# Rows without neighbours: their mean added by a third matmul of each output row block

## The chip, the cores and the metric

The kernel runs on the 8 NeuronCores of one Trainium2 chip. Each core computes 1024 of the 8192 output rows; no data passes between the cores. The metric is the device time in microseconds of the slowest core. The cores' engines work side by side and wait for each other through semaphores: TensorE (matmuls), VectorE and ScalarE (elementwise work), GpSimd and SyncE (here mostly the issuing of transfers).

## The reference

One layer of a hyperbolic graph attention network over 8192 nodes with 256 features, on `h = max(layernorm(x), 0)`, with the result added to `x`:

```
logx = logmap0(h);  Wx = logx[:, 1:] @ W_gcn
h2   = logmap0(proj(expmap0([0, Wx]))) @ W_att
e    = h2 @ a1 + (h2 @ a2).T
att  = softmax(where(adj > 0, e, -9e15), axis=1)
emb  = proj(elu(att @ h2))
out  = x + expmap0(sigmoid(logmap0(emb)))
```

Within a row of `att`, the term `h2 @ a1` is the same for all neighbours and drops out of the softmax. What is left is a weighted mean of `h2` over the neighbours with the weights `exp(h2 @ a2)`. Each row has about 8 neighbours. A row without any has the same logit everywhere, so its softmax is uniform, and it gets the plain mean of `h2` over all nodes.

## The kernel before, in words

*Main stage.* The 8192 source nodes come in 64 tiles of 128. For each tile the core normalizes the nodes, scales them by their weight into `g` (two half-precision parts) and multiplies them with the tile's 128 x 1024 piece of the adjacency matrix (`tile_a`, lines 758 to 772). The PSUM accumulators gather, for two halves `h` of the features, a 128 x 1024 array: feature by output row. Feature 0 of a node is set up so that its sum is the softmax's denominator, so row 0 of half 0 holds one denominator per output row. Three extra columns (`MEANS`) gather the unweighted sums over all nodes.

*After the last tile.* VectorE sums these three columns (line 1262) and spreads the sums over 128 columns (1265); TensorE multiplies them with the joined weights `wj` into `mean_ps`, the mean times N, on all partitions (`mean`, 783 to 787). Meanwhile ScalarE and VectorE evict the accumulators from PSUM into the SBUF array `agg` (`evict`, lines 578 and 1159), and VectorE copies the mean to `mean_row` with a factor of 1/N (1269).

*Row blocks.* The 1024 output rows are eight blocks `k` of 128. TensorE computes `z = agg[:, rows].T @ wj` in fp32 for each, over two halves, 257 columns wide (`z_rows`, 789 to 801). Column 256 is the block's denominator. In the trace each fp32 matmul stands as two instructions. Five PSUM buffers (`ZBUFS`) hold the blocks; block `k` may start when the buffer of block `k - 5` is free. For each block VectorE

- tests the denominator for zero (`empty_row`, 1165) and adds the test's 0 or 1 to it (`weight_row`, 1169),
- writes `z + test * mean` to SBUF, which fills the rows without neighbours (`fill_row`, 1174), and takes the reciprocal of the denominator (1177);
- ScalarE takes `exp` of the row times the reciprocal (`exp_row`, 584); VectorE clips it to at most 1 and subtracts 1 (`clip_row`, 1182) and combines both branches of elu (`elu_row`, 1186); ScalarE squares the row and sums the squares (`square_row`, 591).

The order on each engine is written out by hand, and each engine works strictly in that order. VectorE's loop is, for each `k`: clip `k`, test `k + 2`, combine `k`, add, fill and reciprocal of `k + 2`. In front of the clips of blocks 6 and 7 stands work for the first batch of four blocks: its scale factor (`tanh_scale`, 1222) and its scaling (`scale_row`, 1230), for which ScalarE's first exponentials of the sigmoid wait (612). ScalarE's loop is exp of `k + 1`, then square of `k`; the logarithms and roots of a batch (598 to 606) follow the batch's last square.

*End.* Behind the square of block 7 come the sigmoid, its norm and the hyperbolic factors, `finish` (1254, 1257) adds the result to `x`, and SyncE stores the rows. A second, exact path for inputs with a wide range of logits follows behind a flag; no instruction of it runs here.

Of the kernel before, what the change touches and what calls it, by code (L numbers as in the profile page):

```python
# [20 lines left out]
ALU = mybir.AluOpType  # L21
ACT = mybir.ActivationFunctionType
AX = mybir.AxisListType
# [26 lines left out]
BANK = 512  # L50
# [20 lines left out]
def after(eng, sem, value):  # L71

    if value > 0:
        eng.wait_ge(sem, value)
# [24 lines left out]
def gnn_kernel(nc, x_nodes, x_rows, adj_a, w_gcn, weights, out):  # L99
    with ExitStack() as ctx:  # L100
# [3 lines left out]
        def sem(name):  # L104
            return ctx.enter_context(nc.semaphore(name))
# [5 lines left out]
        wj = sb("wj", [P, DH, D + 1], F32)  # L111
# [33 lines left out]
        agg = agg_rows.rearrange("p (h k) d -> p h (k d)", h=DH)  # L145


        mean_row = spare[:, 0, :]
        sums_spread = spare[:, 1, :].rearrange("p (h j) -> p h j", h=DH)
# [11 lines left out]
        turn_ps, top_ps, mean_ps = psum[0:3, 7, 0:P], psum[:, 7, P:P + 2], psum[:, 7, 0:D]  # L161


        h32 = g[:, :, :, :].rearrange("p t s d -> p (t s d)").bitcast(F32).rearrange("p (t d) -> p t d", d=D)
# [71 lines left out]
        flag_ready = sem("flag_ready")  # L236
        agg_v = sem("agg_v")
        agg_a = sem("agg_a")
        row_filled = sem("row_filled")
# [223 lines left out]
        def _(act):  # L463
# [114 lines left out]
                    act.activation(dst, src, ACT.Copy, scale=sc[:, 8:9]).then_inc(agg_a, 1)  # L578

            def exp_row(k):  # L580
                act.wait_ge(row_filled, k + 1)
                act.wait_ge(rden_ready, k + 1)
                s = k % RT
                act.activation(exp_rows[:, s, :], elu_rows[:, s, :], ACT.Exp, scale=e8[:, 0, s:s + 1]).then_inc(exp_ready, 1)

            def square_row(k):

# [134 lines left out]
        def _(pe):  # L722
# [97 lines left out]
            with pe.If(is_wide != 0):  # L820
# [11 lines left out]
                for j in range(RT // BRT):  # L832
# [13 lines left out]
                    pe.wait_ge(block_a, j + 1)  # L846
                    pe.wait_ge(block_v, j + 1)
                    for k in range(RT + j * BRT, RT + (j + 1) * BRT):
                        after(pe, row_filled, k - ZBUFS + 1)
                        for h in range(DH):  # L850
                            i = pe.matmul(zp[k % ZBUFS], agg[:, h, (k - RT) * P:(k - RT + 1) * P], wj[:, h, :],
                                          start=(h == 0), stop=(h == DH - 1))
                        i.then_inc(z_ready, 1)

        @block.vector
        def _(dve):
# [299 lines left out]
            def evict(pieces):  # L1156
                dve.wait_ge(top_ready, 1)
                for dst, src in pieces:
                    dve.tensor_scalar(dst, src, sc[:, 8:9], None, ALU.mult).then_inc(agg_v, 1)

            def empty_row(k):

                s, z = k % RT, zp[k % ZBUFS]
                dve.wait_ge(z_ready, k + 1)
                own.go(dve.tensor_scalar(e8[:, 2, s:s + 1], z[:, D:D + 1], 0.0, None, ALU.is_equal))

            def weight_row(k):
                s, z = k % RT, zp[k % ZBUFS]
                own.go(dve.tensor_tensor(e8[:, 3, s:s + 1], z[:, D:D + 1], e8[:, 2, s:s + 1], ALU.add))

            def fill_row(k):
                s, z = k % RT, zp[k % ZBUFS]
                dve.wait_ge(mean_copied, 1)
                dve.scalar_tensor_tensor(out=elu_rows[:, s, :], in0=mean_row, scalar=e8[:, 2, s:s + 1], in1=z[:, 0:D],
                                         op0=ALU.mult, op1=ALU.add).then_inc(row_filled, 1)
                own.settle()
                dve.reciprocal(e8[:, 0, s:s + 1], e8[:, 3, s:s + 1]).then_inc(rden_ready, 1)

            def clip_row(k):
                s = k % RT  # L1180
# [8 lines left out]
            def open_row(k):  # L1189
                empty_row(k)  # L1190
                own.settle()
                weight_row(k)
                fill_row(k)

            def elu_stage(i):

                a, b = BATCHES[i]
                open_row(a)
                open_row(a + 1)
                for k in range(a, b):  # L1200
                    clip_row(k)
                    if k + 2 < b:
                        empty_row(k + 2)
                    own.settle(but=1 if k + 2 < b else 0)
# [58 lines left out]
            own.settle()  # L1263
            for h in range(DH):
                i = dve.tensor_scalar(sums_spread[:, h, :], ones[:, :], sc[:, 20 + h:21 + h], None, ALU.mult)
            i.then_inc(sums_set, 1)
            evict([(agg[:, h, BANK:ROWS_A], acc_a[h][1][:, 0:ROWS_A - BANK]) for h in range(DH)])
            dve.wait_ge(mean_ready, 1)
            dve.tensor_scalar(mean_row, mean_ps, 1.0 / N, None, ALU.mult).then_inc(mean_copied, 1)
            def rows_of(i, work):  # L1270
                for k in range(*BATCHES[i]):
                    work(k)
# [7 lines left out]
                factors(i)  # L1280
                finish(i)

            open_row(0)
            open_row(1)
            for k in range(RT):
                clip_row(k)
                if k + 2 < RT:
                    empty_row(k + 2)
                own.settle(but=1 if k + 2 < RT else 0)
                elu_row(k)  # L1290
                if k + 2 < RT:
                    own.settle()
                    weight_row(k + 2)
                    fill_row(k + 2)
# [122 lines left out]
```

## Time and profile before

| | us |
|---|---|
| three runs | 189.74, 190.48, 190.58 (median 190.48) |
| the profiled execution | 190.32 |
| its span, from the first to the last instruction (core 4) | 189.1 |
| spans of the other cores | 187.2 to 189.1 |
| busy on core 4: TensorE, VectorE, ScalarE | 135.5, 139.2, 114.9 |
| last matmul of the main stage starts | 154.62 |
| row block matmuls | 156.91 to 164.73 |
| square of block 7 starts | 171.21 |

All times within the execution count from the first instruction of the core. A row of the timeline gives the start, the duration, the engine and source line, what is written from what, the shape, the number of merged instructions, and in brackets the idle time ahead and what ended it. PE is TensorE's matmuls, PEld its weight loads, DVE is VectorE, ACT is ScalarE. The start of an instruction to the start of the next one on its engine is often shorter than its duration, as instructions overlap in the pipeline. PEclk is the share of the full TensorE clock that was granted.

### The profile page before, as it was taken

What the parts mean: (1) busy time and instruction counts of PE and PEld (TensorE: products, weight loads), DVE (VectorE), ACT (ScalarE), POOL (GpSimd) and SP (SyncE); (2) the same over time, 40 slices, a digit from 0 to 9 for tenths busy, and PEclk for the clock granted to TensorE, in tenths of its full rate; (3) what the DMA queues carried; (4) which work ended last, traced back from release to release, by engine and by line L of the source; (5) the groups of instructions that cost most, each with busy time, mean ns of one, the idle gap of its engine ahead of it and who ended that gap; (6) DMA issues with size and microseconds to landing.
All of it is one profiled execution on the core that took longest, in us unless ns stands there. A gap on an engine that the chain in (4) does not pass through costs nothing.

```text
span 189.1 us, 4137 instructions; the slowest of 8 cores (187.2 to 189.1 us)
## 1 busy us (share of the span) xinstructions
PE 135.5 (72%) x867; PEld 91.0 (48%) x867; DVE 139.2 (74%) x629; ACT 114.9 (61%) x430; POOL 31.3 (17%) x92
## 2 busy tenths in 40 slices
PE   0039009986999999979579999999999979800000
PEld 0038005654666667646346666666666648600000
DVE  0587994999999899719999999698720127994690
ACT  3198789389889589509959979616000024778810
POOL 1490043005017007000700401101000000000000
PEclk9999955999999999999957999999999999875555
DMA  5999999999999999999999999999350000000033
GB/s 119 356 288 185 169 214 237 195 250 166 167 267 178 134 199 245 210 237 167 181 165 162 172 173 137 163 168 170 55 201 3 0 2 2 3 3 0 2 113 116
DMA packets 12206, 28.24 MB, mean 149 GB/s; under 512 B 528, under 2 KB 2576, under 8 KB 11280
## 3 DMA queue, kind: packets, MB, share of 16 engines
q0 software_dynamic: 8448, 16.78, 58.7%
q1 hardware_dynamic: 3728, 11.14, 18.2%
q14 instruction: 21, 0.17, 0.4%
q8 instruction: 9, 0.15, 0.3%
HBM read 43.65 MB, written 1.05 MB: 236 GB/s over the span
## 4 chain that ended last, share of the span: by engine, by line
PE 35%; DVE 19%; DMA 15%; issue 14%; ACT 8%; another core or an unknown queue 3%; DVEq 1%; POOL 1%; ACTq 0%; POOLq 0%
PE psum L769 16%; DMA ring<-adj_a 12%; PE psum L771 8%; PE psum L770 8%; PE psum L800 3%; DVE ring L907 3%; DVE g L1058 3%; DMA xs<-x_nodes 3%; ACT g L483 2%; DVE st L871 2%; DVE junk_v L898 2%; ACT junk_a L478 1%; DVE xs L1257 1%; ACT junk_a L591 1%
## 5 line engine op out<-in xcount | busy, mean ns | idle before, releaser
L769 PE MATMUL psum<-ring,g 128*128 128x512 bf16 x256 | 100.0, 391 | 15.5 <-DVE g L1058 15.2
L771 PE MATMUL psum<-ring,g 128*128 128x259 bf16 x256 | 71.8, 281 | 0.0
L770 PE MATMUL psum<-ring,g 128*128 128x256 bf16 x256 | 71.5, 279 | 0.0
L771 PEld LDWEIGHTS psum<-ring,g 128*128 128x128 f16 x256 | 25.6, 100 | 32.4 <-issue 3.6
L907 DVE TENSOR_SCALAR ring<-ring,s 128x1024 bf16<-128x1024 bf16 x64 | 30.4, 475 | 10.0 <-DMA ring<-adj_a 10.0
L769 PEld LDWEIGHTS psum<-ring,g 128*128 128x128 f16 x256 | 25.7, 100 | 20.2 <-issue 16.7
L472 ACT ACTIVATE xs<-xs,s 128x256 f32<-128x256 f32 x64 | 31.5, 494 | 6.0 <-DVE s L883 5.9
L1058 DVE SCALAR_TENSOR_TENSOR g<-xs,s,g 128x256 f16<-128x256 f32 x64 | 30.2, 472 | 0.1
L483 ACT ACTIVATE g<-xs,s 128x256 f16<-128x256 f32 x64 | 28.1, 495 | 2.9 <-DVE s L986 2.8
L871 DVE BATCH_NORM_STATS2 st<-xs 128x6 f32<-128x256 f32 x64 | 23.5, 412 | 5.7 <-DMA xs<-x_nodes 5.7
L770 PEld LDWEIGHTS psum<-ring,g 128*128 128x128 f16 x256 | 25.4, 99 | 3.9
L478 ACT ACTIVATE junk_a<-xs 128x255 bf16<-128x255 f32 x64 | 25.6, 401 | 0.0
L898 DVE SCALAR_TENSOR_TENSOR junk_v<-xs,v 128x255 bf16<-128x255 f32 x64 | 23.8, 419 | 0.5 <-DVE sc L1053 0.3
L578 ACT ACTIVATE xs<-psum,sc 128x512 f32<-128x512 f32 (+1 forms) x4 | 2.0, 582 | 22.9 <-PE psum L771 22.9
L429 POOL CAST ring<-s 128x8 bf16<-128x8 f32 x8 | 2.0, 250 | 81.2 <-DVE s L988 81.2
L400 POOL DMA_DIRECT2D ring<-adj_a x16 | 12.5, 785 | 6.1 <-DMA xs<-x_nodes 5.6
L472 ACT ACTIVATION_READ_ACCUMULATOR xs<-xs,s 128x1 f32 x64 | 12.0, 187 | 0.0
L478 ACT ACTIVATION_READ_ACCUMULATOR junk_a<-xs 128x1 f32 x64 | 11.9, 187 | 0.0
L727 PE MATMUL psum<-ring 128*128 128x256 f32 x4 | 2.0, 666 | 12.3 <-DVE ring L1006 12.3
L502 ACT ACTIVATE s<-s 128x8 f32<-128x8 f32 x8 | 1.7, 209 | 14.2 <-DVE s L947 14.2
L1128 DVE TENSOR_REDUCE sc<-psum 3x1 f32<-3x128 f32 x1 | 0.3, 279 | 10.9 <-PE psum L777 10.9
L800 PE MATMUL psum<-wj,xs 128*128 128x257 f32 x32 | 7.8, 407 | 0.0
(145 smaller groups left out, 142.3 us busy)
## 6 DMA issues: line engine op xcount, KB each, us to landing
ring<-adj_a POOLq DMA_DIRECT2D x16, 1024.0 KB, 45.1
xs<-x_nodes SPq DMA_DIRECT2D x7, 1024.0 KB, 10.1
xs<-x_nodes SPq DMA_DIRECT2D x2, 512.0 KB, 6.1
xs<-x_rows SPq DMA_DIRECT2D x1, 1024.0 KB, 5.4
out_rows<-xs SPq DMA_DIRECT2D x3, 256.0 KB, 2.5
ring<-weights SPq DMA_DIRECT2D x1, 384.0 KB, 6.9
ring<-weights SPq DMA_DIRECT2D x1, 256.0 KB, 7.3
out_rows<-xs SPq DMA_DIRECT2D x2, 128.0 KB, 3.2
```

Of the source, the lines that this page charges most:

```text
L400: pool.dma_start(ring[:, slots, 0:ROWS], adj_group(q)).then_inc(adj_loaded[q], 16)
L472: act.activation(h_tile(t), h_tile(t), ACT.Relu, bias=nsum[:, t:t + 1], scale=2.0, accum_out=hs[:, t:t + 1]).then_inc(h_ready, 1)
L478: act.activation(junk_a[:, t % 2, 1:D], h_tile(t)[:, 1:D], ACT.Square, accum_out=ny2[:, t:t + 1]).then_inc(h_squared, 1)
L483: act.activation(g[:, t, 0, :], h_tile(t), ACT.Copy, scale=gr[:, t:t + 1]).then_inc(high_ready, 1)
L769: pe.matmul(acc_a[h][0], lhs, mask[:, ROWS_B:ROWS_B + BANK], **flags)
L770: pe.matmul(acc_b[h], lhs, mask[:, 0:ROWS_B], **flags)
L771: i = pe.matmul(acc_a[h][1], lhs, mask[:, ROWS_B + BANK:ROWS + MEANS], **flags)
L800: i = pe.matmul(zp[k % ZBUFS], agg[:, h, rows], wj[:, h, :], start=(h == 0), stop=(h == DH - 1))
L871: stats.go(dve.bn_stats(st[:, t, :], h_tile(t)))
L898: dve.scalar_tensor_tensor(out=junk_v[:, t % 2, 1:D], in0=h_tile(t)[:, 1:D], scalar=1.0, in1=v[:, 1:D], op0=ALU.mult, op1=ALU.mult, accum_ ...
L907: dve.tensor_scalar(edges, edges, 0.0, beta[:, t:t + 1], ALU.is_gt, ALU.mult).then_inc(mask_ready, 1)
L1058: dve.scalar_tensor_tensor(out=g[:, t, 1, :], in0=h_tile(t), scalar=gr[:, t:t + 1], in1=g[:, t, 0, :], op0=ALU.mult, op1=ALU.subtract).the ...
```

## The change

The fill of the rows without neighbours moves from VectorE to TensorE. VectorE writes one row of 1024 flags, `empties`: 1 where the denominator (row 0 of `agg`, or of the accumulator in PSUM) is zero. It does so in three pieces, ahead of the row blocks. The mean's matmul takes the sums as a stationary operand of one column, so that `mean_ps` is one partition, now with all 257 columns; it is copied to SBUF without the factor 1/N. In column 256 it holds N. `z_rows` gets a third matmul per block, of one partition: the flags of 128 rows times the mean row, added in PSUM. For a row without neighbours that gives N times the mean and a denominator of N, and the division yields the mean; for all others it adds zero. VectorE's test, add and fill go; the reciprocal, the exp and the combine read `z` from PSUM, and a PSUM buffer is free after the combine instead of the fill. Semaphore `row_filled` goes, `empties_set` is new.

```diff
@@ mean, z_rows (TensorE)
-                    i = pe.matmul(mean_ps, sums_spread[:, h, :], wj[:, h, 0:D], start=(h == 0), stop=(h == DH - 1))
+                    i = pe.matmul(mean_ps, sc[:, 20 + h:21 + h], wj[:, h, :], start=(h == 0), stop=(h == DH - 1))
...
                 if k == 3:
                     pe.wait_ge(agg_v, 2)
+                    pe.wait_ge(empties_set, 2)
...
-                after(pe, row_filled, k - ZBUFS + 1)
+                after(pe, elu_ready, k - ZBUFS + 1)
                 rows = slice(k * P, (k + 1) * P)
                 for h in range(DH):
-                    i = pe.matmul(zp[k % ZBUFS], agg[:, h, rows], wj[:, h, :], start=(h == 0), stop=(h == DH - 1))
-                i.then_inc(z_ready, 1)
+                    pe.matmul(zp[k % ZBUFS], agg[:, h, rows], wj[:, h, :], start=(h == 0), stop=False)
+                if k == 0:
+                    pe.wait_ge(mean_copied, 1)
+                if k * P in (0, BANK, ROWS_A):
+                    pe.wait_ge(empties_set, (0, BANK, ROWS_A).index(k * P) + 1)
+                pe.matmul(zp[k % ZBUFS], empties[0:1, rows], mean_row[0:1, :], start=False, stop=True).then_inc(z_ready, 1)
@@ exp_row (ScalarE)
-                act.wait_ge(row_filled, k + 1)
+                act.wait_ge(z_ready, k + 1)
                 act.wait_ge(rden_ready, k + 1)
                 s = k % RT
-                act.activation(exp_rows[:, s, :], elu_rows[:, s, :], ACT.Exp, scale=e8[:, 0, s:s + 1]).then_inc(exp_ready, 1)
+                act.activation(exp_rows[:, s, :], zp[k % ZBUFS][:, 0:D], ACT.Exp, scale=e8[:, 0, s:s + 1]).then_inc(exp_ready, 1)
@@ rows (VectorE)
-            def empty_row(k):
+            def weight_row(k):
 
                 s, z = k % RT, zp[k % ZBUFS]
                 dve.wait_ge(z_ready, k + 1)
-                own.go(dve.tensor_scalar(e8[:, 2, s:s + 1], z[:, D:D + 1], 0.0, None, ALU.is_equal))
-
-            def weight_row(k):
-                s, z = k % RT, zp[k % ZBUFS]
-                own.go(dve.tensor_tensor(e8[:, 3, s:s + 1], z[:, D:D + 1], e8[:, 2, s:s + 1], ALU.add))
-
-            def fill_row(k):
-                s, z = k % RT, zp[k % ZBUFS]
-                dve.wait_ge(mean_copied, 1)
-                dve.scalar_tensor_tensor(out=elu_rows[:, s, :], in0=mean_row, scalar=e8[:, 2, s:s + 1], in1=z[:, 0:D],
-                                         op0=ALU.mult, op1=ALU.add).then_inc(row_filled, 1)
-                own.settle()
-                dve.reciprocal(e8[:, 0, s:s + 1], e8[:, 3, s:s + 1]).then_inc(rden_ready, 1)
+                dve.reciprocal(e8[:, 0, s:s + 1], z[:, D:D + 1]).then_inc(rden_ready, 1)
...
-                dve.scalar_tensor_tensor(out=elu_rows[:, s, :], in0=elu_rows[:, s, :], scalar=e8[:, 0, s:s + 1],
+                dve.wait_ge(rden_ready, k + 1)
+                dve.scalar_tensor_tensor(out=elu_rows[:, s, :], in0=zp[k % ZBUFS][:, 0:D], scalar=e8[:, 0, s:s + 1],
                                          in1=exp_rows[:, s, :], op0=ALU.mult, op1=ALU.max).then_inc(elu_ready, 1)
@@ head (VectorE)
-                own.go(dve.tensor_reduce(sc[:, 20 + h:21 + h], acc_a[h][1][:, ROWS_A - BANK:], AX.X, ALU.add))
-            own.settle()
-            for h in range(DH):
-                i = dve.tensor_scalar(sums_spread[:, h, :], ones[:, :], sc[:, 20 + h:21 + h], None, ALU.mult)
-            i.then_inc(sums_set, 1)
+                ins = dve.tensor_reduce(sc[:, 20 + h:21 + h], acc_a[h][1][:, ROWS_A - BANK:], AX.X, ALU.add)
+            ins.then_inc(sums_set, 1)
             evict([(agg[:, h, BANK:ROWS_A], acc_a[h][1][:, 0:ROWS_A - BANK]) for h in range(DH)])
+
+            def empty(first, width, den):
+                dve.tensor_scalar(empties[0:1, first:first + width], den, 0.0, None, ALU.is_equal).then_inc(empties_set, 1)
+
+            dve.wait_ge(agg_a, 1)
+            empty(0, BANK, agg[0:1, 0, 0:BANK])
             dve.wait_ge(mean_ready, 1)
-            dve.tensor_scalar(mean_row, mean_ps, 1.0 / N, None, ALU.mult).then_inc(mean_copied, 1)
+            dve.tensor_copy(mean_row[0:1, :], mean_ps).then_inc(mean_copied, 1)
+            empty(BANK, ROWS_A - BANK, acc_a[0][1][0:1, 0:ROWS_A - BANK])
+            dve.wait_ge(agg_a, DH + 1)
+            empty(ROWS_A, ROWS_B, agg[0:1, 0, ROWS_A:ROWS])
@@ row loop (VectorE)
                 clip_row(k)
-                if k + 2 < RT:
-                    empty_row(k + 2)
-                own.settle(but=1 if k + 2 < RT else 0)
+                own.settle()
                 elu_row(k)
                 if k + 2 < RT:
-                    own.settle()
                     weight_row(k + 2)
-                    fill_row(k + 2)
```

## Rows read from the trace of the kernel before

**Rows 1.** The head of the page: span of the slowest core.

```profile
span 189.1 us, 4137 instructions; the slowest of 8 cores (187.2 to 189.1 us)
```

**Rows 2.** Stretches of core 4: length, busy times, granted clock, DMA share, GB/s.

```profile
161.00:163.00 2.00, 2.00 (x10) 1.67 (x9) 1.93 (x11) 1.69 (x6) 0.00 (x0) 0.81 0.00 0
```

**Rows 3.** Waits of VectorE in 155 to 190 us: total, times, longest.

```profile
DVE e L1165 <- PE psum L800: 0.4, 1, 0.4
```

**Rows 4.** Timeline, one period of the row loop on VectorE and ScalarE.

```profile
161.13 0.27 DVE L1182 TENSOR_SCALAR xs<-xs 128x256 f32<-128x256 f32 x1
...
161.50 0.48 DVE L1186 SCALAR_TENSOR_TENSOR xs<-xs,e 128x256 f32<-128x256 f32 x1
161.91 0.15 DVE L1169 TENSOR_TENSOR e<-psum,e 128x1 f32<-128x1 f32 x1
...
162.08 0.41 ACT L591 ACTIVATE junk_a<-xs 128x255 bf16<-128x255 f32 x1 [0.27 <-DVE xs L1186]
162.36 0.15 DVE L1177 RECIPROCAL e<-e 128x1 f32<-128x1 f32 x1
...
162.44 0.28 DVE L1182 TENSOR_SCALAR xs<-xs 128x256 f32<-128x256 f32 x1
162.61 0.51 ACT L584 ACTIVATE xs<-xs,e 128x256 f32<-128x256 f32 x1
```

**Rows 5.** Timeline, from the last reciprocal to the last square.

```profile
167.94 0.15 DVE L1177 RECIPROCAL e<-e 128x1 f32<-128x1 f32 x1
168.02 0.14 DVE L1222 SCALAR_TENSOR_TENSOR e<-e 128x4 f32<-128x4 f32 x1
...
169.39 0.29 DVE L1182 TENSOR_SCALAR xs<-xs 128x256 f32<-128x256 f32 x1
...
169.78 0.49 DVE L1186 SCALAR_TENSOR_TENSOR xs<-xs,e 128x256 f32<-128x256 f32 x1
...
171.21 0.41 ACT L591 ACTIVATE junk_a<-xs 128x255 bf16<-128x255 f32 x1 [0.18 <-DVE xs L1186]
```

**Rows 6.** Timeline, from the main stage to the first row block.

```profile
155.00 0.23 DVE L1262 TENSOR_REDUCE sc<-psum 128x1 f32<-128x3 f32 x2 [1.36 <-PE psum L771]
155.05 1.27 ACT L578 ACTIVATE xs<-psum,sc 128x512 f32<-128x512 f32 x2 [22.89 <-PE psum L771]
155.34 0.48 DVE L1265 TENSOR_SCALAR xs<-ones,sc 128x128 f32<-128x128 f32 x2
155.97 1.10 PE L786 MATMUL psum<-wj,xs 128*128 128x256 f32 x4 [1.07 <-DVE xs L1265]
156.91 7.82 PE L800 MATMUL psum<-wj,xs 128*128 128x257 f32 x32
157.18 0.42 DVE L1269 TENSOR_SCALAR xs<-psum 128x256 f32<-128x256 f32 x1 [0.57 <-PE psum L786]
158.05 0.16 DVE L1165 TENSOR_SCALAR e<-psum 128x1 f32<-128x1 f32 x1 [0.44 <-PE psum L800]
```

**Rows 7.** Row matmuls of core 6: duration in ns, first and last start.

```profile
L800 PE MATMUL psum<-wj,xs x32: 377/379/383, 156.1 to 162.8; 128*128 128x257 f32 x32
```

**Rows 8.** Timeline, a matmul of 3 partitions between full ones.

```profile
152.46 0.27 PE L771 MATMUL psum<-ring,g 128*128 128x259 bf16 x1
152.67 0.29 PEld L781 LDWEIGHTS psum<-sc,ones 3*128 3x128 f32 x2 [0.21 <-issue]
152.67 0.38 PE L781 MATMUL psum<-sc,ones 3*128 3x2 f32 x2
...
152.98 0.39 PE L769 MATMUL psum<-ring,g 128*128 128x512 bf16 x1
```

**Rows 9.** Timeline, the same with 128 partitions.

```profile
79.88 0.27 PE L771 MATMUL psum<-ring,g 128*128 128x259 bf16 x1
...
79.99 0.28 PE L756 MATMUL psum<-sc,ones 128*128 128x2 f32 x2
...
80.13 0.38 PE L769 MATMUL psum<-ring,g 128*128 128x512 bf16 x1
```

More of the change, by code:

```diff
@@ L145, in gnn_kernel @@
         agg = agg_rows.rearrange("p (h k) d -> p h (k d)", h=DH)
-        mean_row = spare[:, 0, :]
-        sums_spread = spare[:, 1, :].rearrange("p (h j) -> p h j", h=DH)
+        empties = spare[:, 0:RT // 2, :].rearrange("p k d -> p (k d)")
+        mean_row = spare[:, RT // 2:RT // 2 + 2, :].rearrange("p k d -> p (k d)")[:, 0:D + 1]
         psum = ctx.enter_context(nc.psum_tensor("psum", [P, 8, BANK], F32))
@@ L160, in gnn_kernel @@
         scale_ps, bound_sums = psum[:, 7, 0:1], psum[:, 7, 0:2]
-        turn_ps, top_ps, mean_ps = psum[0:3, 7, 0:P], psum[:, 7, P:P + 2], psum[:, 7, 0:D]
+        turn_ps, top_ps, mean_ps = psum[0:3, 7, 0:P], psum[:, 7, P:P + 2], psum[0:1, 7, 0:D + 1]
         h32 = g[:, :, :, :].rearrange("p t s d -> p (t s d)").bitcast(F32).rearrange("p (t d) -> p t d", d=D)
@@ L238, in gnn_kernel @@
         agg_a = sem("agg_a")
-        row_filled = sem("row_filled")
+        empties_set = sem("empties_set")
         sums_set = sem("sums_set")
@@ L848, in _ @@
                     for k in range(RT + j * BRT, RT + (j + 1) * BRT):
-                        after(pe, row_filled, k - ZBUFS + 1)
+                        after(pe, elu_ready, k - ZBUFS + 1)
                         for h in range(DH):
@@ L1185, in elu_row @@
                 s = k % RT
-                dve.scalar_tensor_tensor(out=elu_rows[:, s, :], in0=elu_rows[:, s, :], scalar=e8[:, 0, s:s + 1],
+                dve.wait_ge(rden_ready, k + 1)
+                dve.scalar_tensor_tensor(out=elu_rows[:, s, :], in0=zp[k % ZBUFS][:, 0:D], scalar=e8[:, 0, s:s + 1],
                                          in1=exp_rows[:, s, :], op0=ALU.mult, op1=ALU.max).then_inc(elu_ready, 1)
-            def open_row(k):
-                empty_row(k)
-                own.settle()
-                weight_row(k)
-                fill_row(k)
             def elu_stage(i):
                 a, b = BATCHES[i]
-                open_row(a)
-                open_row(a + 1)
+                weight_row(a)
+                weight_row(a + 1)
                 for k in range(a, b):
                     clip_row(k)
-                    if k + 2 < b:
-                        empty_row(k + 2)
-                    own.settle(but=1 if k + 2 < b else 0)
+                    own.settle()
                     elu_row(k)
                     if k + 2 < b:
-                        own.settle()
                         weight_row(k + 2)
-                        fill_row(k + 2)
             def elu_norm(i):
@@ L1261, in _ @@
             for h in range(DH):
-                own.go(dve.tensor_reduce(sc[:, 20 + h:21 + h], acc_a[h][1][:, ROWS_A - BANK:], AX.X, ALU.add))
-            own.settle()
-            for h in range(DH):
-                i = dve.tensor_scalar(sums_spread[:, h, :], ones[:, :], sc[:, 20 + h:21 + h], None, ALU.mult)
-            i.then_inc(sums_set, 1)
+                ins = dve.tensor_reduce(sc[:, 20 + h:21 + h], acc_a[h][1][:, ROWS_A - BANK:], AX.X, ALU.add)
+            ins.then_inc(sums_set, 1)
             evict([(agg[:, h, BANK:ROWS_A], acc_a[h][1][:, 0:ROWS_A - BANK]) for h in range(DH)])
+            def empty(first, width, den):
+                dve.tensor_scalar(empties[0:1, first:first + width], den, 0.0, None, ALU.is_equal).then_inc(empties_set, 1)
+            dve.wait_ge(agg_a, 1)
+            empty(0, BANK, agg[0:1, 0, 0:BANK])
             dve.wait_ge(mean_ready, 1)
-            dve.tensor_scalar(mean_row, mean_ps, 1.0 / N, None, ALU.mult).then_inc(mean_copied, 1)
+            dve.tensor_copy(mean_row[0:1, :], mean_ps).then_inc(mean_copied, 1)
+            empty(BANK, ROWS_A - BANK, acc_a[0][1][0:1, 0:ROWS_A - BANK])
+            dve.wait_ge(agg_a, DH + 1)
+            empty(ROWS_A, ROWS_B, agg[0:1, 0, ROWS_A:ROWS])
             def rows_of(i, work):
@@ L1281, in work_rows @@
                 finish(i)
-            open_row(0)
-            open_row(1)
+            weight_row(0)
+            weight_row(1)
             for k in range(RT):
                 clip_row(k)
-                if k + 2 < RT:
-                    empty_row(k + 2)
-                own.settle(but=1 if k + 2 < RT else 0)
+                own.settle()
                 elu_row(k)
                 if k + 2 < RT:
-                    own.settle()
                     weight_row(k + 2)
-                    fill_row(k + 2)
                 if k == HALF:
```

## The prediction

> **What bounds the kernel now.** The page's slices were read first: TensorE is full until some 155 us and idle after 165 us, and the edited code lies between, so I went straight to the stretch 155 to 172 us of core 4, the slowest core, with a span of 189.1 us [rows 1]. The waits of VectorE in that stretch come next: VectorE waited for an output-row matmul once, for 0.4 us, and for none of the other seven row blocks [rows 3]. So TensorE runs ahead and the row loop is VectorE's. The timeline shows its period: from one clip to the next 162.44 - 161.13 = 1.31 us [rows 4], in which VectorE clips, tests, combines, adds, fills and takes the reciprocal without a gap. The reader is to see that no matmul ends last there. TensorE's own pace stands in the row matmuls of core 6, which keep one pace throughout: first start 156.1, last 162.8, so 6.7 us over 31 steps = 0.216 us each [rows 7]; a row block is four of them, 0.865 us, well under 1.31.
>
> What the row loop hands on: the eighth reciprocal at 167.94, the scale factor of the first four rows 0.08 us behind it, then their scaling, then the clip of row 6 at 169.39 and at 171.21 the square of row 7 [rows 5]. From there to the last store ScalarE and VectorE alternate on work that the diff doesn't touch; it moves with that square.
>
> **The change, part by part.** *Head.* Removed: the two spreads of the sums (start 155.34, end 155.82). The mean's matmul started 0.15 us behind that end, at 155.97; it now waits only for the two reductions, which end at 155.23, so it starts at about 155.38 and its last result is there 1.10 us later, at 156.48 [rows 6]. It keeps four TensorE instructions; their one stationary column I cost like 128 (bounds: 0.1 us sooner; 0.3 later if it stalls like the narrow matmul below). The first row block then waits for ScalarE's two evictions, which end at 155.05 + 1.27 = 156.32, so its first matmul starts at 156.40 instead of 156.91 [rows 6], and four steps put its last start + 0.216 at 157.26.
>
> VectorE's part of the head: the test of 512 denominators (from SBUF, one partition) follows its evictions at about 156.1 and is hidden by the mean's matmul. The copy of the mean starts 0.11 us after it as before, at 156.59, and takes 0.42 [rows 6], so it is done at 157.01, before TensorE asks for it at 157.26. The new waits of TensorE therefore cost nothing; if they did, all eight row blocks are queued behind, at one for one. The other two tests (256 elements each, at most 0.42 us like the copy) end by 157.8, before the first row block is ready. ScalarE's third eviction, on which the last test waits, follows at 156.32 with half the elements of one that took 0.6, so it is over by 156.9.
>
> *VectorE's row.* Removed per row: test, add and fill. What stays: clip to combine 0.39 (169.39 to 169.78, nothing between) [rows 5], combine to next 0.41, reciprocal to clip 0.08 [rows 4]: 0.88 us for 1.31. Combine now reads PSUM, as the removed fill did; I cost that at nothing. The PSUM buffers now come free at the combine instead of the fill, for the row block five later, whose matmuls start over 3 us behind it: nothing. If VectorE alone set the pace, the eight rows would lose some 3 us.
>
> *TensorE's row.* Added: a third fp32 matmul per row block, one partition high and 257 columns wide, that is two more instructions: 6 x 0.216 = 1.30 us by streaming alone. The trace has no matmul one partition high, but one three partitions high, in fp32, 2 columns wide, between full ones [rows 8]. From the start of the matmul ahead to the start of the one behind it takes 152.98 - 152.46 = 0.52 us, and its weight load doesn't begin until 0.21 us after the matmul ahead began. The same with 128 partitions, also fp32 and 2 columns, takes 80.13 - 79.88 = 0.25 us [rows 9]. The excursion to the small height and back costs 0.27 us more. The profile puts the 0.21 down to issue, not to a semaphore. Of the 0.31 from start to return, 0.12 lies between the two instructions and is covered by the first one's 0.216 us of streaming here; what stays is 0.10 on the way in, about 0.17 on the way out. I take 0.26 per row block, bounds 0 (only three-high stalls, or it is paid once) and 0.41 (0.52 less the 0.11 of an ordinary step: nothing of the excursion is covered). Period: 1.30 + 0.26 = 1.56 us, bounds 1.30 and 1.71.
>
> The Trainium skill, "TensorEngine Tiling (Array Packing)", Key Properties, says that going from one tiling mode to another drains the engine. By that rule the stall comes at each of the sixteen changes of height, which agrees with the 0.10 and 0.17 us of the trace and gives the 1.56; read as a peculiarity of that one spot, the row would give 1.30, the second rival below.
>
> *The sum.* First reciprocal: 157.26 + 0.10 + 2 x 0.216 for the last stream, and as before some 0.27 from there to VectorE: 158.05, the time at which the first test started before [rows 6]. The eighth: 158.05 + 7 x 1.56 = 168.95, where it was 167.94 [rows 5]: 1.0 us later. TensorE now ends last in each row. The wait decides also because of what is queued behind it: on VectorE the eighth reciprocal stands ahead of the first batch's scale factor, the scaling of four rows, and the clips of rows 6 and 7, so these and ScalarE's sigmoid of the first batch stand until it comes, and the whole tail shifts by 1.0. That is made against the profiled execution's own 190.32 us (span 189.1 [rows 1] and 1.2 around it): 191.3; the median of the runs shown is 0.16 above it, so 191.5.
>
> **The rivals.**
> *The clock.* Core 4's granted clock is down at 0.81 in 161 to 163 us, between its two levels (1.2 and 2.4 GHz), some 4 us into the row matmuls [rows 2]; core 6's matmuls of 0.216 us show the upper one [rows 7]. That costs nothing while VectorE sets the pace. With TensorE setting it, streaming is 1.30 / 0.81 = 1.60 and the period 1.86 for the five to six row blocks behind 160 us: 1.7 us more, total +2.7, time 193.2. For it: it is there on the slowest core, and this stage gets longer. Against: one execution, not all cores, and a stalling engine works less.
>
> *No stall.* Period 1.30, the first reciprocal at 157.96, the eighth at 157.96 + 9.08 = 167.04, 0.9 us sooner than before: 189.6. The point from which it decides: 7 periods must fit between 158.05 and 167.94, so a period under 1.41 makes the kernel faster, over it slower.
>
> *Faster.* The third matmul lies beside its neighbours. Then TensorE runs at 0.865 and the loop between VectorE and ScalarE decides: exp 0.51 and 0.10 to the clip, 0.39 to the combine, 0.58 to the square, 0.53 to the exp of two rows on [rows 4] make 2.11 us for two rows, 1.06 each. Eighth reciprocal 158.05 + 7 x 1.06 = 165.5, 2.5 us sooner: 188.0. The Trainium skill, "TensorE: Matmul & The Clock Gate", Part 3, lets small matmuls in different strips of the array run side by side. Against it here: the neighbours cover all strips, and the small matmul of [rows 8] overlapped nothing.
>
> *Dearer excursion.* Period 1.71: 158.2 + 12.0 = 170.2, +2.2, time 192.7; with a full fp32 weight load uncovered each way, still more.
>
> **How the numbers follow.** Forecast (stall 0.26, clock 1.00 where it counts) 0.44; clock 0.21; no stall 0.18; beside 0.07; dearer 0.10. The likeliest gives 191.5. A measurement of this kernel tells 0.5%, 0.95 us, from no change: under 189.53 is faster, over 191.43 slower. Faster: 0.07 and a third of the no-stall case, 0.13. Slower: the clock and dearer cases, 0.31, and a little over half of the forecast, which lies on the bound, 0.24: 0.55. Same: the rest, 0.32. The range for 8 in 10 runs from the no-stall case, 189.5, to the clock case, 193.3.
>
> **What would show it.** Row matmuls in groups of four and two with two gaps per group, and 1.5 to 1.6 us from group to group; VectorE waiting on TensorE at nearly every reciprocal; the first exp at about 158.3 instead of 159.1; the eighth reciprocal near 169. Weight loads of the small matmuls that begin under the matmul ahead would prove the stall wrong; a period near 1.06 set by exp and square would prove the whole bound wrong.

## The result, and the profile after

Five runs of each kernel on the same chip: the kernel before took 189.97 us, the changed kernel 191.89 us (medians). The ratio is 1.0101, with a 95% interval of 1.0073 to 1.013: 1.92 us slower, between 1.4 and 2.5. 191.5 had been forecast, with slower as the likeliest sign. The total came out close; how it is made up did not, as the sections below show.

The profiled execution of the changed kernel took 193.17 us, the longest of its five and 1.57 more than its span. The page shows the slowest core, core 6; its head and the busy times are these:

```profile
span 191.6 us, 4120 instructions; the slowest of 8 cores (186.4 to 191.6 us)
...
PE 140.6 (73%) x867; PEld 92.0 (48%) x883; DVE 135.9 (71%) x606; ACT 114.8 (60%) x430; POOL 31.3 (16%) x92
```

The span alone misleads. This core came out of its main stage 1.47 us later than core 4 of before did: its two reductions start at 156.47, those of before at 155.00 [rows 6]. The main stage is the same in both kernels, and its end scatters by several microseconds between the cores of one execution (151.3 to 156.5 here). So from here on every time is counted from the start of those reductions on its own core. Counted so, the eight reciprocals lie within 0.04 us of each other on the eight cores, and a hundredth is worth reading.

The head and the first row blocks on the timeline of core 6 (start, duration, engine, line, operation, then the idle time before it and what ended that):

```profile
156.47 0.23 DVE L1246 TENSOR_REDUCE sc<-psum 128x1 f32<-128x3 f32 x2 [1.36 <-PE psum L771]
...
156.84 1.03 PE L786 MATMUL psum<-wj,sc 128*1 128x257 f32 x4 [0.48 <-DVE sc L1246]
...
157.98 0.41 DVE L1256 COPY xs<-psum 1x257 f32<-1x257 f32 x1 [0.17 <-PE psum L786]
...
158.06 1.11 PE L801 MATMUL psum<-wj,xs 128*128 128x257 f32 x4 [0.20 <-issue]
...
159.10 0.29 PEld L806 LDWEIGHTS psum<-xs 1*128 1x128 f32 x2 [0.33 <-issue]
159.10 0.70 PE L806 MATMUL psum<-xs 1*128 1x257 f32 x2
...
159.73 1.14 PE L801 MATMUL psum<-wj,xs 128*128 128x257 f32 x4
159.91 0.17 DVE L1170 RECIPROCAL e<-psum 128x1 f32<-128x1 f32 x1 [0.98 <-PE psum L806]
...
161.42 1.14 PE L801 MATMUL psum<-wj,xs 128*128 128x257 f32 x4
162.49 0.29 PEld L806 LDWEIGHTS psum<-xs 1*128 1x128 f32 x2 [0.33 <-issue]
162.49 0.70 PE L806 MATMUL psum<-xs 1*128 1x257 f32 x2
```

L801 is the four full-height matmuls of a row block, L806 the added one, two instructions one partition high. From one group of four to the next is 161.42 - 159.73 = 1.69 us. Six steps of 0.216 [rows 7] would be 1.30; so each trip to the small height and back costs 0.39. Between two full matmuls a weight load begins together with the matmul ahead of it. That of the small pair begins 0.31 behind the start of the matmul ahead (158.79 to 159.10), with 0.33 idle put down to issue.

The merged rows hide where the 0.39 lies. Read in narrow windows, the same core shows single instructions: the last full matmul ahead of the first small pair, the second small one, and the second full one behind it.

```profile
158.79 0.38 PE L801 MATMUL psum<-wj,xs 128*128 128x257 f32 x1
...
159.42 0.38 PE L806 MATMUL psum<-xs 1*128 1x257 f32 x1
...
160.05 0.38 PE L801 MATMUL psum<-wj,xs 128*128 128x257 f32 x1
```

With the starts at 159.10 and 159.73 from above, four steps in a row take 0.31, 0.32, 0.31 and 0.32 instead of 0.216: from full to small, from the first small one to the second, from small to full, and from the first full one to the second. So each of the two changes of height costs about 0.09 in the step across it and 0.105 in the step behind it (from the unrounded starts).

VectorE now stands behind that. Its waits on the same core in 155 to 190 us (total, times, longest):

```profile
DVE e L1170 <- PE psum L806: 5.9, 8, 1.5
```

Eight reciprocals, eight waits for the small matmul, where before there was one wait in the whole stretch [rows 3]. The end of the row stage, answering [rows 5]:

```profile
171.75 0.17 DVE L1170 RECIPROCAL e<-psum 128x1 f32<-128x1 f32 x1 [0.51 <-PE psum L806]
171.93 0.16 DVE L1206 SCALAR_TENSOR_TENSOR e<-e 128x4 f32<-128x4 f32 x1
...
173.32 0.29 DVE L1175 TENSOR_SCALAR xs<-xs 128x256 f32<-128x256 f32 x1
...
173.78 0.48 DVE L1180 SCALAR_TENSOR_TENSOR xs<-psum,e,xs 128x256 f32<-128x256 f32 x1 [0.17 <-DVE xs L1175]
...
175.27 0.41 ACT L591 ACTIVATE junk_a<-xs 128x255 bf16<-128x255 f32 x1 [0.32 <-DVE xs L1180]
```

The eighth reciprocal comes 15.28 us behind the reductions; before it came at 12.94 (167.94 - 155.00). That is about 2.3 us, not the 1.0 of the forecast. The clip and the combine of a row are 0.46 apart instead of 0.39, and the scale factor starts 0.18 behind the reciprocal instead of 0.08.

The clock did not enter. The stretches of core 6 (length, busy times and counts by engine, granted clock, DMA share, GB/s):

```profile
160.00:165.00 5.00, 5.00 (x19) 2.84 (x19) 1.92 (x8) 2.39 (x7) 0.00 (x0) 1.00 0.01 2
165.00:170.00 5.00, 5.00 (x19) 2.84 (x19) 2.62 (x9) 3.40 (x12) 0.00 (x0) 1.00 0.03 7
```

The granted clock is at the upper of its two levels through the row loop here, where [rows 2] showed 0.81 on core 4 before. The cores that show less in 165 to 170 us (core 5 has 0.86) had run out of matmuls part way through.

One table gathers what the kernels of this study did behind the main stage, in us from the start of the two reductions; columns two to four are the same on all eight cores within 0.06, the last is the median of the eight cores:

| kernel | first reciprocal | eighth reciprocal | end of VectorE's last instruction on data | from there to the end of the span |
|---|---|---|---|---|
| before | 3.87 | 12.94 | 29.18 | 4.91 |
| changed | 3.41 | 15.25 | 31.75 | 3.50 |
| e1: 128 partitions | 3.22 | 12.39 | 28.85 | 3.48 |
| e2: no third matmul | 2.88 | 11.01 | 27.41 | 3.28 |
| e3: pairs of rows | 3.40 | 13.89 | 30.38 | 3.84 |
| e4: bf16, 128 partitions | 3.54 | 11.52 | 27.88 | 3.66 |
| e5: 64 partitions | 3.41 | 15.26 | 31.79 | 3.99 |
| e6: bf16, 1 partition | 3.18 | 12.89 | 29.42 | 3.73 |
| e7: changed, VectorE padded | 3.41 | 15.25 | 31.74 | 4.88 |
| e8: before, VectorE padded | 3.87 | 12.94 | 29.17 | 3.55 |
| e9: e4 with one wait less | 3.53 | 11.38 | 27.94 | 3.44 |

The changed kernel is 2.57 us later at the end of VectorE's work, and gets 1.4 back behind it. That give-back was in no step of the forecast.

### The profile page after: what moved, and what is told of

It is laid out like the page before. It is cut to its first block, busy times and chain, and to the rows that moved or that the text cites. A ratio compares the mean times of both kernels' runs of the same rounds, so it can differ in the third digit from the quotient of the medians.

```text
span 191.6 us, 4120 instructions; the slowest of 8 cores (186.4 to 191.6 us)
## 1 busy us (share of the span) xinstructions
PE 140.6 (73%) x867; PEld 92.0 (48%) x883; DVE 135.9 (71%) x606; ACT 114.8 (60%) x430; POOL 31.3 (16%) x92
## 4 chain that ended last, share of the span: by engine, by line
PE 38%; DVE 18%; DMA 16%; issue 14%; ACT 7%; another core or an unknown queue 3%; DVEq 1%; POOL 0%; ACTq 0%; POOLq 0%
PE psum L769 14%; DMA ring<-adj_a 12%; PE psum L770 8%; PE psum L771 8%; PE psum L801 4%; DMA xs<-x_nodes 4%; DVE ring L912 3%; DVE g L1063 3%; PE psum L806 3%; ACT g L483 2%; DVE st L876 2%; DVE junk_v L903 2%; ACT junk_a L478 1%; DVE xs L1241 1%
## 5 line engine op out<-in xcount | busy, mean ns | idle before, releaser
L769 PE MATMUL psum<-ring,g 128*128 128x512 bf16 x240 | 93.9, 391 | 15.7 <-DVE g L1063 15.5
L801 PE MATMUL psum<-wj,xs 128*128 128x257 f32 x32 | 9.1, 405 | 0.2 <-issue 0.2
```

The source lines that it names most:

```text
L769: pe.matmul(acc_a[h][0], lhs, mask[:, ROWS_B:ROWS_B + BANK], **flags)
```

## The experiments

**e1: the same matmul, 128 partitions high.** GpSimd clears the flags and the mean's rows once, in the main stage; 127 partitions add zeros.

```diff
+ pool.wait_ge(low_ready, XRING)
+ pool.memset(spare[:, 0:RT // 2 + 2, :], 0.0).then_inc(zeros_set, 1)
...
- pe.matmul(zp[k % ZBUFS], empties[0:1, rows], mean_row[0:1, :], start=False, stop=True)
+ pe.matmul(zp[k % ZBUFS], empties[0:P, rows], mean_row[0:P, :], start=False, stop=True)
```

> The small matmul reads all 128 partitions instead of 1: GpSimd has set the 127 others of the flags and of the mean row to zero during the main stage. The same two fp32 instructions per row block, the same columns; only the height changes. All stretches are counted from the first reduction behind the main stage; the eighth reciprocal starts at 12.94 us in the kernel before and at 15.26 in the changed one, and VectorE's last instruction ends at 29.18 and 31.76. Theory (each change of height stalls TensorE, 0.20 us in and 0.20 out): the period falls from 1.69 to 6 x 0.216 = 1.30 us, the eighth reciprocal comes at about 12.3, the last instruction ends at 28.8; time within 0.5% of before. Rival (the stall comes with any third matmul, by its other source or its accumulation): period 1.69, last end 31.76, time as the changed kernel's.

Measured: 189.28 us against 190.46 for the kernel before (ratio 0.9953, 0.9924 to 0.9981). TensorE on the timeline of core 4:

```profile
160.57 0.60 PE L810 MATMUL psum<-xs 128*128 128x257 f32 x2
161.00 1.03 PE L805 MATMUL psum<-wj,xs 128*128 128x257 f32 x4
161.87 0.59 PE L810 MATMUL psum<-xs 128*128 128x257 f32 x2
162.30 1.03 PE L805 MATMUL psum<-wj,xs 128*128 128x257 f32 x4
```

Period 1.30 us, six steps of 0.216: four in 0.87 and two in 0.43, with nothing between. The same number of instructions and columns, more rows in each, and 0.39 us less per row block. The whole excess of 1.69 over 1.30 belongs to the height. Against the kernel before, VectorE's work ends only 0.3 us sooner; the other 1.4 us that the profile shows lie behind that work and have another cause (e7 and e8).

**e3: half as many changes of height.** Two row blocks share one trip: full k, small k, small k+1, full k+1.

```diff
- for k in range(RT):
-     z_rows(k)
+ for k in range(0, RT, 2):
+     z_pair(k)      # z_full(k, True); z_small(k, False); z_small(k + 1, True); z_full(k + 1, False)
```

> The small matmuls of two row blocks stand together: full k, small k, small k+1 (which opens its buffer), full k+1. The same instructions, half as many changes of height. Theory (the stall is paid per change of height): 12 x 0.216 + 0.40 = 2.99 us for two row blocks, 1.50 each, eighth reciprocal 1.55 us sooner than the changed kernel's, at 13.7, last end 30.2. Rival (it is paid per small matmul, whatever stands beside it): 1.69, 15.26, 31.76.

Measured: 190.9 us (one execution). TensorE, core 4:

```profile
158.83 1.13 PE L812 MATMUL psum<-xs 1*128 1x257 f32 x4
159.89 2.00 PE L803 MATMUL psum<-wj,xs 128*128 128x257 f32 x8
161.82 1.13 PE L812 MATMUL psum<-xs 1*128 1x257 f32 x4
```

161.82 - 158.83 = 2.99 us for two rows, where twelve steps are 2.59: again 0.40 over, but once for two rows. The cost is per change of height, not per small matmul: two small matmuls with their weight loads still stand there for two rows, and a price on each of them would have left 0.40 per row.

**e5: 64 partitions high.** As e1, with `P // 2` in place of `P`.

> As the run with 128 partitions, but the small matmul reads 64: one of them the flags and the mean row, 63 zeros. Theory (TensorE stalls whenever the height in use changes, also between 128 and 64): period 1.69 us, eighth reciprocal at 15.1 from the first reduction, last end 31.6. Rival (the stall belongs to the 32-row height alone, or shrinks with the height): period between 1.30 and 1.5, eighth reciprocal 12.4 to 13.8, last end 28.9 to 30.3.

Measured: 192.67 us (one execution). TensorE, core 4:

```profile
159.12 0.70 PE L810 MATMUL psum<-xs 64*128 64x257 f32 x2
159.74 1.14 PE L805 MATMUL psum<-wj,xs 128*128 128x257 f32 x4
160.81 0.70 PE L810 MATMUL psum<-xs 64*128 64x257 f32 x2
```

160.81 - 159.12 = 1.69, the period of the changed kernel. The stall does not shrink as the matmul grows towards full height; half height pays the whole of it.

**e6: one partition high, in bf16.** The flags in bf16 and the mean as a bf16 part and the bf16 rest, so two small matmuls of one instruction each in place of one of two.

```diff
- pe.matmul(zp[k % ZBUFS], empties[0:1, rows], mean_row[0:1, :], start=False, stop=True)
+ pe.matmul(zp[k % ZBUFS], empties[0:1, rows], mean_high[0:1, :], start=False, stop=False)
+ pe.matmul(zp[k % ZBUFS], empties[0:1, rows], mean_low[0:1, :], start=False, stop=True)
```

> As the bf16 run, but one partition high. Theory (0.20 us in and 0.20 out whatever the type): period 4 x 0.216 + 2 x 0.108 + 0.40 = 1.48 us, eighth reciprocal at 13.9, last end 30.4. Rival (the stall is made of fp32 weight loads, so bf16 nearly escapes it): period 1.1 to 1.2, eighth reciprocal 11.5 to 12, last end 28.

Measured: 190.26 us (one execution). TensorE and its weight loads, core 4:

```profile
161.83 0.28 PE L807 MATMUL psum<-xs 1*128 1x257 bf16 x1
...
161.95 0.27 PE L808 MATMUL psum<-xs 1*128 1x257 bf16 x1
162.15 0.73 PEld L802 LDWEIGHTS psum<-wj,xs 128*128 128x128 f32 x4 [0.21 <-issue]
...
163.21 0.09 PEld L807 LDWEIGHTS psum<-xs 1*128 1x128 bf16 x1 [0.33 <-issue]
163.22 0.28 PE L807 MATMUL psum<-xs 1*128 1x257 bf16 x1
```

Period 163.22 - 161.83 = 1.39. Streaming is 0.865 + 2 x 0.11 (the bf16 pace, below) = 1.08, so the stall is some 0.30. The group of four up to the small pair takes 163.22 - 162.15 = 1.07 as in the changed kernel. The step back from small to full is 162.15 - 161.95 = 0.20, which is 0.09 over the bf16 pace of 0.11, and behind the fp32 pair it was 0.31, also 0.09 over 0.216. So a change of height is no cheaper when a bf16 matmul is left. The 0.10 that is saved lies between the two small instructions: 161.95 - 161.83 = 0.12, which is 0.01 over the pace, where the fp32 pair took 0.32. The step behind a change is dear when the matmul that is entered is fp32. Neither theory had this; the one without a difference by type expected 1.48, the other 1.1 to 1.2.

**e2: no third matmul at all.** The kernel's own test writes the larger of the denominator and a tiny constant instead of the flag.

> The third matmul is left out, so rows without neighbours don't get the mean (their denominator is only kept from zero, by a maximum in place of each flag test). VectorE's and ScalarE's row loop is that of the changed kernel. Theory (TensorE alone costs the time, the row loop is lighter as forecast): period 1.06 to 1.10 us, set by the round of exp, clip, combine and square; first reciprocal at 2.75, eighth at 10.3, last end at 26.8. Rival (reading PSUM and the new waits keep VectorE near its old pace): period about 1.3, eighth reciprocal 11.9, last end 28.4.

Measured: 188.19 us (one execution). The reciprocals of core 4 follow each other by 0.92 to 1.22 us, and by 1.84 at the last, where ScalarE's logarithms of the first four rows stand in the way; the last end is 27.41, between the two theories (26.8 and 28.4). This is the loop of VectorE and ScalarE by itself. It prices the third matmul of the changed kernel at 31.75 - 27.41 = 4.3 us, of which e1 takes back 2.9 by height alone (31.75 - 28.85).

**e4: 128 partitions high and in bf16.** e1 and e6 together, to bring TensorE under that loop.

```diff
+ pe.matmul(zp[k % ZBUFS], empties[0:P, rows], mean_high[0:P, :], start=False, stop=False)
+ pe.matmul(zp[k % ZBUFS], empties[0:P, rows], mean_low[0:P, :], start=False, stop=True)
```

> Flags in bf16 and the mean row as two bf16 parts (high and rest), all 128 partitions high with zeros below: two bf16 instructions per row block at half the fp32 streaming, no change of height. TensorE's period is 4 x 0.216 + 2 x 0.108 = 1.08 us, that of the loop between VectorE and ScalarE about the same. The second part of the mean makes the first row block some 0.3 us later than without it. Theory: first reciprocal 3.2, eighth 10.8, last end 27.3, 1.9 us under the kernel before; time about 188.3 to 188.8, ratio 0.990 to 0.994. Rival (a change of type stalls like a change of height): period 1.48, last end 30.0, slower than before.

Measured: 187.9 us against 190.46 (ratio 0.9874, 0.983 to 0.9918), 2.4 us faster than the kernel before. TensorE, core 4:

```profile
159.81 0.27 PE L811 MATMUL psum<-xs 128*128 128x257 bf16 x1
159.92 0.27 PE L812 MATMUL psum<-xs 128*128 128x257 bf16 x1
160.03 1.03 PE L806 MATMUL psum<-wj,xs 128*128 128x257 f32 x4
160.90 0.27 PE L811 MATMUL psum<-xs 128*128 128x257 bf16 x1
```

The two added instructions take 0.11 us each, and a row block 160.90 - 159.81 = 1.09. VectorE's waits in 155 to 170 us on the same core say that the bound has left TensorE:

```profile
DVE xs L1186 <- DVE xs L1181: 1.4, 8, 0.2
DVE e L1176 <- PE psum L812: 1.1, 2, 0.6
```

Two reciprocals wait for a matmul, the first two, and six do not. This is the version that beats both kernels; by the profiles 1.3 us of that lie in the row stage (29.18 against 27.88) and 1.25 behind VectorE's work. It came out 0.6 us later at the end than expected (27.88, not 27.3).

**e9: one wait less.** The 1.4 us of the row above are eight times 0.17: VectorE's combine waits for its own clip. In before the two stood 0.39 apart with no such idle time [rows 5], now 0.46. Ahead of the combine the changed code waits twice, for the clip and for the reciprocal, and the second is already passed (the clip's order sees to it). e9 is e4 without it, with 16 instructions that are never run added to VectorE's program to keep its length.

```diff
- dve.wait_ge(rden_ready, k + 1)
```

> The bf16 run at full height, without VectorE's wait for the reciprocal in front of the combine (ScalarE's exp, on which the clip waits, has waited for the same one); 16 instructions that never run keep VectorE's program as long as in the bf16 run. Theory (the second wait in front of the combine costs 0.07 us a row: clip to combine is 0.46 us with both waits and was 0.39 in the kernel before): clip to combine 0.39, the last two rows 0.14 us sooner, the other rows held by TensorE's 1.09 us; last end 27.7 instead of 27.88; time ratio 0.983 to 0.990. Rival (the 0.46 comes from reading PSUM or from the settled clip): clip to combine stays 0.46, last end 27.88.

Measured: 187.82 us against 190.65 (ratio 0.9886, 0.9841 to 0.9931), the same as e4 by time. VectorE, core 4, in the row loop and at the end:

```profile
160.35 0.29 DVE L1181 TENSOR_SCALAR xs<-xs 128x256 f32<-128x256 f32 x1
...
160.75 0.48 DVE L1185 SCALAR_TENSOR_TENSOR xs<-psum,e,xs 128x256 f32<-128x256 f32 x1
...
178.56 0.17 DVE L1243 SCALAR_TENSOR_TENSOR xs<-e,xs 128x4 f32<-128x4 f32 x1
178.96 1.67 DVE L1246 SCALAR_TENSOR_TENSOR xs<-xs,e 128x255 f32<-128x255 f32 x4 [0.23 <-issue]
```

The step is back at 0.40, so the second wait costs 0.07 each time. The gain is kept almost to the end: L1243, the last but one, starts 25.86 us behind the reductions (178.56 - 152.70) and in e4 26.13. Then VectorE stands idle for 0.23 us with nothing but issue in front of it, on all eight cores, and the last end is 27.94, 0.06 later than in e4. No other kernel of this study has a gap at that place. What the instruction waited for the trace does not say.

**e7 and e8: the length of VectorE's program.** In before, VectorE's last end-of-program instruction ends 1.0 to 1.7 us behind the last one of every other engine, on all cores (on core 0, 4.88 us behind its last work, the others 3.41); in the changed kernel it ends together with them. What the change does to VectorE's program besides its work is that it gets 78 instructions shorter. e7 puts 78 into the changed kernel, e8 puts 50 into the kernel before, in a branch that is entered for other inputs only, so that nothing more is executed.

```diff
+ for _ in range(78):        # e8: 50
+     dve.memset(tmp[:, 0:1], 0.0)
```

> The changed kernel with 78 instructions that never run in VectorE's second path, so that VectorE's program is as long as that of the kernel before. In the kernel before, VectorE's last instruction ends the span 1.0 to 1.6 us behind the other engines' last ones, on each core looked at; in the changed kernel and its variants it ends with them. Theory (the place of VectorE's last instructions in its program decides that, the row stage has no part in it): the last VectorE result still ends at 31.76, but the span's end moves 1.0 to 1.6 us away from it; time 0.5 to 0.8% over the changed kernel's. Rival (it is chance, or hangs on the row stage): nothing moves.

> The kernel before with 50 instructions that never run in VectorE's second path, so that VectorE's program ends at the same place within a block of 128 instructions as the changed kernel's. Theory: VectorE's last instruction ends with the other engines', the last result stays at 29.18 from the first reduction, the time falls by 1.0 to 1.6 us, ratio 0.992 to 0.995. Rival: nothing moves, ratio 1.000.

Measured: e7 192.46 us against 190.23 (ratio 1.0152, 1.0041 to 1.0262); e8 189.51 against the same (0.9959, 0.9922 to 0.9997). By time alone e7 is not told apart from the changed kernel (1.0073 to 1.013); the profiles decide. The last VectorE work on core 4 and the span, first before, then e8, the changed kernel, and e7:

```profile
core 4 of [0, 1, 2, 3, 4, 5, 6, 7], span 189.1 us
...
182.53 1.66 DVE L1257 SCALAR_TENSOR_TENSOR xs<-xs,e 128x255 f32<-128x255 f32 x4
```

```profile
core 4 of [0, 1, 2, 3, 4, 5, 6, 7], span 187.3 us
...
181.74 1.66 DVE L1257 SCALAR_TENSOR_TENSOR xs<-xs,e 128x255 f32<-128x255 f32 x4
```

```profile
core 4 of [0, 1, 2, 3, 4, 5, 6, 7], span 188.9 us
...
183.80 1.66 DVE L1241 SCALAR_TENSOR_TENSOR xs<-xs,e 128x255 f32<-128x255 f32 x4
```

```profile
core 4 of [0, 1, 2, 3, 4, 5, 6, 7], span 189.0 us
...
182.67 1.66 DVE L1241 SCALAR_TENSOR_TENSOR xs<-xs,e 128x255 f32<-128x255 f32 x4
```

From the end of that row to the end of the span: 4.9 us before, 3.9 in e8, 3.4 changed, 4.6 in e7. Over eight cores the medians are 4.91, 3.55, 3.50 and 4.88, and up to VectorE's last end each padded kernel is its own unpadded one to 0.01 us. Padding takes the 1.4 us away from the one kernel and gives it back to the other. So it goes with the length of VectorE's program, and not with anything the changed code does. It is not longer-is-slower: the padded kernel before is the longer and the faster. The kept traces show what goes with it. Behind the last work, four packets of 8 KB start on the queue that brings instructions, on each of the eight cores, in before and in e7; in every other kernel of this study there are three. And in those two kernels VectorE's last instruction comes 2.3 to 2.7 us behind the one ahead of it, in the others 0.6 to 1.6 (2.3 on one core of e5). I take it that VectorE waits there for its last instructions, and that this depends on where the end of the program falls. That is argued: the trace does not say which engine a packet is for, and no run moved the end step by step.

## Why the prediction came out close, and where it failed

**The bound.** It held that the row loop belonged to VectorE and would pass to TensorE, with a wait at nearly every reciprocal. The trace has eight of eight. The rival in which the third matmul lies beside its neighbours is refuted: each small weight load begins only 0.31 us behind the start of the matmul ahead, when its 0.216 of streaming are over.

**The stall.** The mechanism was the right one, and its kind is shown: e1 takes it away by height alone, e3 halves it by halving the changes. The Trainium skill, "TensorEngine Tiling (Array Packing)", Key Properties, says that a change of tiling mode drains the engine. By that rule a matmul of 64 partitions between full ones stalls TensorE too, and e5 measures the 1.69 us of the changed kernel; the trace agrees.

The size was wrong. The term of 0.26 us per row block measured 0.39, next to the upper bound of 0.41 and to the period of the "dearer excursion" rival (1.69 against 1.71), which was given a chance of 0.10. The single starts name the parts. The step into the small height was right: 0.10 forecast, 0.09 measured. The way out was put at 0.17 and measures 0.09: in [rows 8] the whole step had been taken, without the 0.11 that an ordinary step takes in [rows 9]. What failed is the part held "covered": in [rows 8] the unrounded starts of the two instructions of the small matmul lie 0.13 apart, in [rows 9] 0.03, and that extra 0.10 was expected to vanish under the first one's 0.216 of streaming. It did not; the step takes 0.32. The same 0.105 comes once more on the return, between the first two full instructions. [rows 8] could not show that, as the matmul behind the return is bf16 there, and e6 shows that a bf16 one does not pay it. So 0.10 + 0.17 stands against 0.09 + 0.105 + 0.09 + 0.105. Seven periods at 1.69 instead of 1.56 are 0.93 us.

**The head.** The forecast had the first reciprocal 3.05 us behind the reductions; core 6 has 3.44. The mean's own steps were right: matmul 0.37 behind (0.38 forecast), copy at 1.51 (1.59). The first row block, though, starts at 1.59 instead of 1.40. What holds it is ScalarE's second eviction, as the forecast had it, and that ends at 1.31 as forecast; but from there to the first matmul 0.08 was allowed and 0.25 to 0.28 passed. In the trace TensorE's wait for the eviction is over 0.04 behind its end, a second wait, long passed, follows another 0.11 behind (0.14 on core 6), then the weight load, then the matmul. e2 has one wait more at this place, for a flag test that ends at 1.32, and starts at 152.89 - 151.22 = 1.67, 0.11 later than the changed kernel on the same core; there the profile names the eviction:

```profile
152.89 1.32 PE L803 MATMUL psum<-wj,xs 128*128 128x257 f32 x5 [0.27 <-ACT xs L578]
```

In the kernel before, the mean's matmul was still running when these waits were over, so they cost nothing. The mean's one stationary column, for which a bound of 0.3 had been named, shows no cost: its four steps take 0.22 each. Of the rest of the 0.39, 0.08 is the first step of the block (0.29 instead of 0.216) and 0.10 the dear step inside the small pair. TensorE's new waits, for the mean and the flags, cost nothing, as forecast.

**The tail.** "It moves with that square" held but for 0.26 us, of which the rows name 0.24: the second wait ahead of the combine in the two rows behind the eighth reciprocal (2 x 0.07), and a scale factor 0.10 later (e4, with the same code there, has it 0.08 behind the reciprocal as before; why is open). The step counted what stays of VectorE's row by durations and left out that a wait that is already passed has a price. With this the row stage is reconciled: 0.39 + 0.93 + 0.26 = 1.58 us over the forecast of 1.0 make, to rounding, the 2.57 that the table shows.

**The end of the program.** The forecast held everything behind the last square to move as a block. It gave 1.4 us back. None of the rows that the forecast was made from shows this part, since end-of-program instructions do not count as work.

**The sum.** 2.57 - 1.42 = 1.15 us by the profiles; the timed runs say 1.92 (1.4 to 2.5). The forecast of 191.5 was thus saved by two errors of opposite sign, 1.6 too little in the row stage and 1.4 too much behind it. That is luck, and so is part of the rest: 191.5 was 1.0 on top of a median of 190.48, the five runs put the kernel before at 189.97, and the measured change is nearly twice the forecast one. Of the difference of some 0.7 between profile and runs the cause stays open: e1 shows one like it (its profile would give -1.8, its runs -0.9, -1.4 to -0.4), while for e4 (-2.5 and -2.4), e7 (2.5 and 2.9) and e8 (-1.4 and -0.8) the profile lies inside the interval of the runs. One profiled execution holds one sample of the main stage's end, which scatters by more than this.

**The other rivals.** The clock did not fall in the row loop: the granted share stays 1.00 on all eight cores up to the last row matmul. The rival without a stall is what e1 built: it gave the eighth reciprocal at 12.04 and 189.6 us; e1 had 12.39 and 189.28, the time by way of the same 1.4 us at the end of the program. Its turning point, a period under 1.41 for a faster kernel, stands between e1 (1.30, faster) and the changed kernel (1.69, slower), and e3 at 1.50 lies on its side of it. e6, at 1.39, does so at the eighth reciprocal (12.89 against 12.94) and no longer at VectorE's last end (29.42 against 29.18): the 0.26 of the tail is in between.

## What to carry to other kernels

In this kernel, moving work from VectorE to an idle TensorE paid only where the new matmul kept the height of its neighbours: filling it with zeros to 128 partitions took the stall away, and gathering two short ones halved it. Price a switch from rows that have the same types on both sides of it, and step by step: the step across it, less an ordinary step, and the first step behind it. Do not take a gap as covered by longer streaming before a row shows it. Before a few tenths are put down to an edit, compare the part of the span behind the last work: there this kernel held 1.4 us that belongs to the length of a program and can be moved by instructions that never run.

## What the runs showed of the hardware that was not expected

- A change of matmul height costs TensorE about 0.09 us in the step across it, from fp32 and from bf16 alike, at 1 and (in fp32) at 64 partitions. The step behind it, between the first two instructions, costs 0.105 more when they are fp32 and 0.01 when they are bf16.
- A wait that had already been passed delayed TensorE's first row block by 0.11 us: 1.57 in the changed kernel, 1.67 in e2 with one wait more.
- A second wait ahead of a VectorE instruction costs 0.07 us even when it has long been passed: 0.46 against 0.39 to 0.40 from clip to combine.
- The end of the program took 1.4 us more or less with VectorE's instruction count alone: 4.91 and 3.50 us in the two kernels, 3.55 and 4.88 when they were padded. The long ends have a fourth 8 KB packet of instructions behind the last work, the short ones three.
